# The sum over the states of a Mamba block, kept as [channel, token] or as [token, channel]

## The chip, the cores and the metric

The kernel runs as one program on the 8 cores of one Trainium2 chip. Each core takes two of the 16 batch elements and exchanges nothing with the others. The metric is the device time of the slowest core in microseconds (us).

## The reference

A picture of 96 x 96 is cut into 36 patches and projected to tokens of 192 channels; with a class token and 77 text tokens there are T = 114 tokens per element. Then comes a residual two-direction Mamba block and a residual attention block with three experts. The part that matters here is the Mamba block:

```python
xz = einsum('bld,ed->bel', layernorm(h), in_proj_w)      # 192 -> 2 x 384
xin, z = xz[:, :384], xz[:, 384:]
# for each direction (the second on the reversed sequence):
xc = silu(causal_conv4(xin) + conv_bias)
dt, B, C = ...                                            # projections of xc; 16 states
h_t = h_{t-1} * exp(dt_t * A) + dt_t * B_t * u_t          # u = xc, scan over the tokens
y_t = sum_n h_t[n] * C_t[n] + D * u_t                     # the sum over the states
out_d = y * silu(z)
h = h + einsum('bdl,od->blo', out_forward + out_backward, out_proj_w)
```

The gate is the same for both directions, so the kernel adds both y first and multiplies once by silu(z).

## The kernel before

Everything is in [channel, token] layout: the 384 inner channels are DK = 3 blocks of 128 partitions, and the free dimension holds NT = 228 tokens (two elements of 114). A whole-width tile is 128 x 684 (three blocks of 228).

**Head.** Patch projection, centring, the input projection, convolution on TensorE and VectorE, SiLU on ScalarE; x_proj and dt_proj give B, C and dt. `gate_proj(i)` projects one block of z, 128 x 228, as two float32 matmuls (the contraction over 192 is cut in two), so six in all: `gate_proj(0)` ahead of `x_proj(0)`, `gate_proj(1)` behind it, `gate_proj(2)` behind `dt_proj`. ScalarE turns them to silu(z) in `zs` (line 363 for the first, line 384 for the other two together).

**Loop.** 32 steps S (16 states in each of two directions), written out in pairs. For each step TensorE spreads the row B over the partitions (`spread_b`, a bfloat16 matmul into bank 4), VectorE forms the scan's input `bu` (line 557) and scans (line 570), ScalarE makes the decays `dA` (line 334) up to eight steps ahead, GpSimd multiplies the states by C to `hc` (line 293), and TensorE adds `hc` into PSUM with the identity as weights (`add`): one matmul of 228 columns for block 2 (bank `Y2` = 7) and one of 456 for blocks 0 and 1 (bank `Y01` = 6). A float32 matmul is two MATMUL rows in the trace. The `between` steps place other TensorE work into this loop: x_proj and dt_proj of the second direction, the D*u term (`skip`, pairs 5 to 7), the value weights (`wvp`) and the centring of the residual (`centre`, pairs 13 and 15). Semaphore `ysum` gives `hc` buffers back to GpSimd; there are four.

**Tail.** VectorE multiplies the last two states by C and adds them (lines 597 and 604); `add(LAST)` ends the sum; VectorE multiplies the PSUM sum by `zs` (line 610), block 2 first (`Y_ORDER`); TensorE projects each block out, two float32 matmuls per block (`woutc`); VectorE copies the result (line 614), and the layer norm and the attention block follow.

Every matmul of the helper `mm` has line 730; a transpose has line 982.

Of the kernel before, what the change touches and what calls it, by code (L numbers as in the profile page):

```python
# [13 lines left out]
ACT = mybir.ActivationFunctionType  # L14
# [43 lines left out]
def fusion_block(nc, pat_in, wtok_in, c96_in, txt_in, win_in, c128_in, wdt_in, wout_in, wqk_in, wvp_in, wg2_in,  # L58
                 qc_in, mask_in, back_in, out, c_rows):
    ctx = ExitStack()  # L60
    with ctx:
        def sb(name, shape, dtype=F32):
            return ctx.enter_context(nc.sbuf_tensor(name, shape, dtype))
# [51 lines left out]
        xc = sb("xc", [128, 2, DK, NT])  # L115
        zs = sb("zs", [128, DK, NT])
        rows = sb("rows", [64, 2, NT])
        cbc = sb("cbc", [128, 2, NS, NT])
# [21 lines left out]
        rscl = sb("rscl", [T, B, E])  # L140
        probT = sb("probT", [T, B, E, T])

# [5 lines left out]
        def bank(k, p=128, n=NT, at=0):  # L148
            return ps[0:p, k, at:at + n]
# [5 lines left out]

        B_ROW, PREP, Y01, Y2 = 4, 5, 6, 7

# [7 lines left out]

        def gate_bank(i):

            return bank(5) if i == 0 else bank(7, 128, NT, (i - 1) * NT)

# [9 lines left out]
        def taps_done(k, i):  # L179
# [6 lines left out]
                 "high0 mid0 low0 high1 mid1 low1 less0 less1 c_out c_in0 c_in1 c_in2 c_in3 negA0 negA diag "  # L186
                 "dtp xabs xexp xlog w w1 r dtv dtuv x1 spread bu dA hs hc hc_last ysum ysum_last skip zp zs "
                 "wvp wvo yg opc cenO sqO varO rstdO xnO qke g1e glp gm1 gm2 gex wmean woutc small vp q0 sc mx "
# [127 lines left out]
        def _(ac):  # L316
# [45 lines left out]
            ac.wait_ge(s["zp"], 1)  # L362
            ac.activation(zs[:, 0, :], gate_bank(0), ACT.Silu).then_inc(s["zs"], 1)
            ac.wait_ge(s["tap"], 5)
# [13 lines left out]
            for S in range(NS):  # L378
                decay(S)
                if S == ACT_AT["silu"]:  # L380

                    ac.preload_act_table(ACT.Silu)
                    ac.wait_ge(s["zp"], DK)
                    ac.activation(flat(zs[:, 1:DK, :]), bank(7, 128, 2 * NT), ACT.Silu).then_inc(s["zs"], 1)
                    for i in range(CONV_POOL):
                        ac.wait_ge(s["cv1"], i + 1)
                        ac.activation(xc[:, 1, i, :], bank(5 + i), ACT.Silu, bias=cb[:, 1, i:i + 1]).then_inc(s["xcs"], 1)
                    ac.preload_act_table_set(SETS)
# [29 lines left out]
            for S in range(NS, STEPS):  # L418
                decay(S)
                if S in ACT_AT["wvo"]:  # L420

                    e = ACT_AT["wvo"].index(S)
                    ac.wait_ge(s["wvp"], e + 1)
                    ac.activation(flat(wvo[:, e, :, :]), bank(PREP, CP + 1, CK * C), ACT.Copy).then_inc(s["wvo"], 1)  # L424

            for m in range(CK):
# [45 lines left out]
        def _(ve):  # L472
# [134 lines left out]
            ve.wait_ge(s["zs"], 2)  # L607
            for i in Y_ORDER:
                ve.wait_ge(s["ysum_last"], 2 if i < 2 else 1)
                ve.tensor_tensor(zs[:, i, :], bank(Y01, 128, NT, i * NT) if i < 2 else bank(Y2), zs[:, i, :], ALU.mult)\  # L610
                  .then_inc(s["yg"], 1)
            for m in range(CK):
# [115 lines left out]
        def _(pe):  # L728
# [23 lines left out]

            def gate_proj(i):
                in_proj(DK + i, gate_bank(i), xnA).then_inc(s["zp"], 1)

# [30 lines left out]
            def add(S):  # L786

                if S < LAST - 1:
                    pe.wait_ge(s["hc"], S + 1)
                if S == 0:  # L790
                    pe.wait_ge(s["zs"], 2)
                    pe.wait_ge(s["xcs"], 2 * DK)
                for n, (y, i0, i1) in enumerate(((bank(Y2), 2, DK), (bank(Y01, 128, 2 * NT), 0, 2))):
                    if S == LAST:
                        pe.wait_ge(s["hc_last"], n + 1)
                    last = mm(y, ident, hc[:, S % NHC, i0 * NT:i1 * NT], S == 0, S == LAST, skip_group_check=True)
                    if S == LAST:
                        last.then_inc(s["ysum_last"], 1)
                if S < LAST - 1:
                    last.then_inc(s["ysum"], 1)  # L800
# [41 lines left out]
            for i in range(DK):  # L842
                dt_proj(0, i, bank(DT_BANK[i]))
            gate_proj(2)

# [11 lines left out]
            def between(at):  # L857
# [20 lines left out]
                if at in PE_AT["skip"]:  # L878

                    i = PE_AT["skip"].index(at)  # L880
                    if i == 0:
                        pe.wait_ge(s["diag"], 1)
                    for d in range(2):
                        mm(bank(Y01, 128, NT, i * NT) if i < 2 else bank(Y2), diagD[:, DK * d + i, :], xc[:, d, i, :],
                           False, False, skip_group_check=True)
                if at in PE_AT["wvp"]:
# [25 lines left out]
            add(LAST)  # L912

            pe.wait_ge(s["woutc"], CK)
            for n, k in enumerate(Y_ORDER):
                pe.wait_ge(s["yg"], n + 1)
                for m in range(CK):
                    last = mm(bank(CEN[m], CM), woutc[:, k, m, :], zs[:, k, :], False, n == DK - 1, skip_group_check=True)
                    if n == DK - 1:
                        last.then_inc(s["opc"], 1)  # L920
# [166 lines left out]
```

## Time and profile before

| | us |
|---|---|
| device time, median of 3 runs (lowest, highest) | 135.82 (135.75, 137.57) |
| span of the profiled execution, slowest core (core 6) | 134.0 |
| spans of the eight cores | 129.4 to 134.0 |
| busy: TensorE, VectorE, GpSimd, ScalarE | 104.2, 103.8, 69.0, 66.9 |

The span is counted from the first to the last instruction of the slowest core. Of the profiled execution no device time stands beside its span; the median is 1.8 us longer, which is what lies around the instructions. Times below are from the span's start on core 6. PE is TensorE, PEld its weight loads, DVE VectorE, ACT ScalarE, POOL GpSimd. The granted clock is 1.00 at 2.4 GHz and 0.50 at 1.2 GHz.

### The profile page before, as it was taken

The page shows a single profiled execution, that of the slowest core. Times are in us where ns is not written, and L with a number is a line of the kernel's source. Part 1 is how long each engine was busy: PE and PEld are TensorE (multiplying, and loading weights), DVE is VectorE, ACT ScalarE, POOL GpSimd, SP SyncE. Part 2 cuts the span into 40 slices and gives each one's busy share as a digit, 9 for nine tenths or more (in the row PEclk, how much of TensorE's full clock was granted, in tenths as well). Part 3 has the DMA queues.
Part 4 walks back from the last instruction along what each step waited for, and adds up shares of the span by engine and source line. Part 5 has one row for each costly group of instructions (what it writes and reads, how often), then busy time and mean ns, then how long its engine had stood idle before and what let it go on. Part 6 is the DMA issues. An engine that isn't in the chain of part 4 may idle for free. (4 is left out here: it accounts for less than half of the span.)

```text
span 134.0 us, 1398 instructions; the slowest of 8 cores (129.4 to 134.0 us)
## 1 busy us (share of the span) xinstructions
PE 104.2 (78%) x420; PEld 72.3 (54%) x420; DVE 103.8 (77%) x153; ACT 66.9 (50%) x167; POOL 69.0 (51%) x64
## 2 busy tenths in 40 slices
PE   6799998996128886959376969998856585999993
PEld 2387868885026344526245635654444262686992
DVE  0011729529999999999999999999999998445951
ACT  3001180882999893999119605279950000274820
POOL 7004637007545866886979886688668730030000
PEclk9999999999965899999997797799999999999999
DMA  3995000066950189000000000000000000000002
GB/s 108 192 296 171 0 0 0 0 148 112 279 252 2 11 135 419 0 0 0 2 0 0 5 0 0 0 0 0 0 0 0 0 0 0 0 0 7 0 0 52
DMA packets 3381, 7.34 MB, mean 55 GB/s; under 512 B 1439, under 2 KB 2433, under 8 KB 3118
## 3 DMA queue, kind: packets, MB, share of 16 engines
q1 hardware_dynamic: 3374, 7.26, 19.9%
q8 instruction: 3, 0.05, 0.2%
q14 instruction: 4, 0.03, 0.1%
HBM read 7.05 MB, written 0.20 MB: 54 GB/s over the span
## 5 line engine op out<-in xcount | busy, mean ns | idle before, releaser
L293 POOL TENSOR_TENSOR hc<-hs,cbc 128x684 f32<-128x684 f32 x30 | 49.9, 1683 | 18.7 <-DVE hs L570 15.0
L570 DVE TENSOR_TENSOR_SCAN hs<-dA,ps 128x684 f32<-128x684 f32 x32 | 48.7, 1558 | 0.2
L730 PE MATMUL ps<-hc,c 128*128 128x228 f32 (+1 forms) x124 | 42.9, 490 | 1.5 <-DVE hc L604 1.5
L334 ACT ACTIVATE dA<-dt,negA 128x226 f32<-128x226 f32 x96 | 37.3, 472 | 8.5 <-DVE dt L588 5.7
L730 PEld LDWEIGHTS ps<-hc,c 128*128 128x128 f32 x124 | 24.5, 207 | 10.5 <-issue 7.0
L557 DVE TENSOR_TENSOR ps<-dtu,ps 128x684 f32<-128x684 f32 x32 | 26.1, 855 | 0.0
L730 PE MATMUL ps<-b_parts,sel 128*128 128x228 bf16 x32 | 6.3, 281 | 20.5 <-DVE ps L557 19.1
L730 PEld LDWEIGHTS ps<-b_parts,sel 128*128 128x128 bf16 x32 | 2.1, 101 | 30.9 <-DVE ps L557 25.7
L428 ACT ACTIVATE sq<-cenA 96x228 f32<-96x228 f32 x2 | 0.8, 393 | 17.3 <-DVE cenA L614 17.3
L251 POOL TENSOR_TENSOR diagC<-c 128x512 f32<-128x512 f32 x3 | 3.1, 1037 | 8.8 <-DMA c<-in_c 8.8
L730 PE MATMUL ps<-hT,c 96*96 96x228 f32 (+1 forms) x16 | 5.2, 480 | 2.5 <-DVE ps L557 1.9
L730 PE MATMUL ps<-xin,diagC 128*128 128x228 f32 (+3 forms) x24 | 6.7, 436 | 0.6 <-DVE xin L505 0.6
L344 ACT ACTIVATE sq<-cenA 96x228 f32<-96x228 f32 x2 | 0.8, 392 | 11.8 <-DVE cenA L489 11.8
L311 POOL TENSOR_TENSOR xnO<-cenA,rstd 96x456 f32<-96x456 f32 x1 | 1.1, 1149 | 10.6 <-ACT rstd L321 10.6
L476 DVE TENSOR_TENSOR hT<-c 96x4 f32<-96x4 f32 x1 | 0.2, 161 | 8.1 <-DMA c<-in_c 8.1
L730 PEld LDWEIGHTS ps<-xin,diagC 128*128 128x128 f32 x24 | 5.4, 238 | 1.6 <-issue 1.2
L424 ACT ACTIVATE wvo<-ps 97x384 f32<-97x384 f32 x3 | 1.5, 490 | 9.6 <-PE ps L730 9.6
L281 POOL TENSOR_TENSOR spl<-spl,spw 128x228 f32<-128x228 f32 x3 | 2.0, 667 | 7.6 <-DVE spw L535 7.6
L730 PEld LDWEIGHTS ps<-hT,c 96*96 96x96 f32 (+1 forms) x16 | 3.3, 221 | 4.0 <-issue 3.3
L730 PE MATMUL ps<-cenA,win 96*128 96x228 f32 x12 | 5.1, 595 | 0.0
L730 PEld LDWEIGHTS ps<-pat,wtok 128*96 128x96 f32 x24 | 3.9, 279 | 1.7 <-issue 1.7
L730 PE MATMUL ps<-pat,wtok 128*96 128x72 f32 x24 | 4.1, 369 | 0.8 <-DMA wtok<-in_wtok 0.8
(155 smaller groups left out, 154.4 us busy)
## 6 DMA issues: line engine op xcount, KB each, us to landing
cbc<-c_rows SPq DMA_DIRECT2D x2, 1596.0 KB, 8.5
wtok<-in_wtok SPq DMA_DIRECT2D x2, 288.0 KB, 5.1
win<-in_win SPq DMA_DIRECT2D x2, 288.0 KB, 7.4
c<-in_c SPq DMA_DIRECT2D x1, 522.0 KB, 7.9
cbc<-c_rows SPq DMA_DIRECT2D x2, 228.0 KB, 4.7
wqk<-in_wqk SPq DMA_DIRECT2D x1, 312.0 KB
wvp<-in_wvp SPq DMA_DIRECT2D x1, 289.5 KB
wout<-in_wout SPq DMA_DIRECT2D x1, 288.0 KB, 7.7
```

The costliest lines, as they stand in the source:

```text
L251: gp.tensor_tensor(dst, ident.rearrange("p (o n) -> p o n", o=1).to_broadcast([128, n, 128]), src.rearrange("p (a o) -> p a o", o=1).to_br ...
L281: gp.tensor_tensor(spl[:, i, :], spl[:, i, :], spw[:, i, :], ALU.subtract).then_inc(s["u"], 1)
L293: gp.tensor_tensor(hc[:, S % NHC, :].rearrange("p (i n) -> p i n", i=DK), hs[:, S % NHS, :].rearrange("p (i n) -> p i n", i=DK), cbc[:, d, ...
L311: gp.tensor_tensor(xnO[0:CP, :, :], cenO[0:CP, :, :], rstd[0:CP, :].rearrange("p (o n) -> p o n", o=1).to_broadcast([CP, CK, NT]), ALU.mult)\
L334: ac.activation(bt(dA[:, d, n % NDA, i * NT:(i + 1) * NT])[:, :, lo:hi], bt(dt[:, d, i, :])[:, :, lo:hi], ACT.Exp, scale=negA[:, d, i, n:n ...
L344: ac.activation(sq[:, m, :], cenA[0:CP, m, :], ACT.Square).then_inc(s["sqA"], 1)
L424: ac.activation(flat(wvo[:, e, :, :]), bank(PREP, CP + 1, CK * C), ACT.Copy).then_inc(s["wvo"], 1)
L428: ac.activation(sq[:, m, :], cenO[0:CP, m, :], ACT.Square).then_inc(s["sqO"], 1)
L476: ve.tensor_tensor(h4[:, :, :, 0], cls.rearrange("p (k o) -> p k o", o=1).to_broadcast([CP, CK, B]), pos[:, :, 0:1].to_broadcast([CP, CK, ...
L557: ve.tensor_tensor(bu(S).rearrange("p (i n) -> p i n", i=DK), dtu[:, d, :, :], b_row(S).rearrange("p (o n) -> p o n", o=1).to_broadcast([1 ...
L570: ve.tensor_tensor_scan(o, a, b_, 0.0, op0=ALU.mult, op1=ALU.add).then_inc(s["hs"], 1)
L730: return pe.matmul(o, w, x, start=start, stop=stop, **kw)
```

## The change

y and z are kept as [token, channel], 114 partitions x 384, one PSUM bank for each element b.

- `gate_proj(b)` now has the tokens as weights and 384 columns of `win` as moving data: two matmuls of 384 columns for each of two elements. The third `gate_proj`, behind dt_proj, is gone. ScalarE writes silu(z) to `zT`, one 114 x 384 activation for each element.
- `add(S)`: six transposes (block x element) instead of two matmuls. Each has `hc`, 128 x 114, as weights and the identity, 128 columns, as moving data, and adds into PSUM in transpose mode.
- `skip`: per block and direction two matmuls with `xc` as weights and 128 columns of `diagD`, instead of one with 228.
- Tail: two multiplications of 114 x 384 by `zT` instead of three of 128 x 228; six transposes back (`back_bank`); VectorE copies block 2 (128 x 228), ScalarE blocks 0 and 1 (128 x 456); then the same output projection.
- `probT` takes the place of a tile that is no longer read; it moves no work.

```diff
+        def gate_bank(b):
+            return bank((5, 7)[b], T, DI)
+        BACK = (0, 1)
+        def back_bank(i, at, n):
+            return bank(BACK[0], 128, n, i * NT + at) if i < 2 else bank(BACK[1], 128, n, at)
+        def y_block(b, i):
+            return bank(Y[b], T, 128, 128 * i)
...
-            ac.activation(zs[:, 0, :], gate_bank(0), ACT.Silu).then_inc(s["zs"], 1)
+            ac.activation(zT[:, 0, :], gate_bank(0), ACT.Silu).then_inc(s["zs"], 1)
...
-                    ac.activation(flat(zs[:, 1:DK, :]), bank(7, 128, 2 * NT), ACT.Silu).then_inc(s["zs"], 1)
+                    ac.activation(zT[:, 1, :], gate_bank(1), ACT.Silu).then_inc(s["zs"], 1)
...
+            ac.wait_ge(s["back_t"], B * DK)
+            ac.activation(flat(zs[:, 0:2, :]), bank(BACK[0], 128, 2 * NT), ACT.Copy).then_inc(s["yg"], 1)
...
-            for i in Y_ORDER:
-                ve.wait_ge(s["ysum_last"], 2 if i < 2 else 1)
-                ve.tensor_tensor(zs[:, i, :], bank(Y01, 128, NT, i * NT) if i < 2 else bank(Y2), zs[:, i, :], ALU.mult)\
-                  .then_inc(s["yg"], 1)
+            for b in range(B):
+                ve.wait_ge(s["ysum_last"], b + 1)
+                ve.tensor_tensor(zT[:, b, :], bank(Y[b], T, DI), zT[:, b, :], ALU.mult).then_inc(s["ygT"], 1)
+            ve.wait_ge(s["back_t"], B)
+            ve.tensor_copy(zs[:, 2, :], bank(BACK[1])).then_inc(s["yg2"], 1)
...
-            def gate_proj(i):
-                in_proj(DK + i, gate_bank(i), xnA).then_inc(s["zp"], 1)
+            def gate_proj(b):
+                for k in range(CK):
+                    last = mm(gate_bank(b), xnA[0:CP, k, b * T:(b + 1) * T], win[:, k, DI:2 * DI], k == 0, k == CK - 1)
+                last.then_inc(s["zp"], 1)
...
-                for n, (y, i0, i1) in enumerate(((bank(Y2), 2, DK), (bank(Y01, 128, 2 * NT), 0, 2))):
-                    if S == LAST:
-                        pe.wait_ge(s["hc_last"], n + 1)
-                    last = mm(y, ident, hc[:, S % NHC, i0 * NT:i1 * NT], S == 0, S == LAST, skip_group_check=True)
-                    if S == LAST:
-                        last.then_inc(s["ysum_last"], 1)
+                for i in Y_ORDER:
+                    if S == LAST:
+                        pe.wait_ge(s["hc_last"], 1 if i == 2 else 2)
+                    for b in range(B):
+                        last = mm(y_block(b, i), hc[:, S % NHC, i * NT + b * T:i * NT + (b + 1) * T], ident,
+                                  S == 0 and i == Y_ORDER[0], S == LAST, is_transpose=True, skip_group_check=True)
+                        if S == LAST and i == Y_ORDER[-1]:
+                            last.then_inc(s["ysum_last"], 1)
...
-            gate_proj(2)
...
-                        mm(bank(Y01, 128, NT, i * NT) if i < 2 else bank(Y2), diagD[:, DK * d + i, :], xc[:, d, i, :],
-                           False, False, skip_group_check=True)
+                        for b in range(B):
+                            mm(y_block(b, i), xc[:, d, i, b * T:(b + 1) * T], diagD[:, DK * d + i, :],
+                               False, False, skip_group_check=True)
...
+            for i in Y_ORDER:
+                for b in range(B):
+                    pe.wait_ge(s["ygT"], b + 1)
+                    pe.transpose(back_bank(i, b * T, T), zT[:, b, 128 * i:128 * (i + 1)], ident[0:T, 0:T])\
+                      .then_inc(s["back_t"], 1)
+
             pe.wait_ge(s["woutc"], CK)
             for n, k in enumerate(Y_ORDER):
-                pe.wait_ge(s["yg"], n + 1)
+                pe.wait_ge(s["yg2"] if n == 0 else s["yg"], 1)
```

## Rows read from the trace of the kernel before

**Rows 1.** The slowest core: span and granted TensorE clock.

```profile
core 6: 134.0 us, clock 0.949
```

**Rows 2.** Stretches of 2 us in the scan: busy time per engine, granted clock (PEclk).

```profile
38.00:40.00 2.00, 0.72 (x3) 0.69 (x4) 1.90 (x3) 1.97 (x4) 1.41 (x1) 0.50 0.48 204
...
70.00:72.00 2.00, 0.33 (x3) 0.36 (x4) 2.00 (x3) 2.00 (x6) 1.96 (x2) 0.97 0.00 0
72.00:74.00 2.00, 2.00 (x7) 1.79 (x6) 2.00 (x2) 2.00 (x6) 2.00 (x2) 0.50 0.00 0
74.00:76.00 2.00, 2.00 (x6) 1.30 (x6) 2.00 (x4) 1.71 (x5) 2.00 (x2) 0.68 0.00 0
...
100.00:102.00 2.00, 1.97 (x7) 0.84 (x5) 2.00 (x2) 0.00 (x0) 1.92 (x2) 1.00 0.00 0
```

**Rows 3.** Chain of waits by time, the end: start us, us, what.

```profile
112.43 3.52 PE ps L730 x14
...
116.42 1.48 PE ps L730 x6
...
119.87 1.92 PE ps L730 x10
```

**Rows 4.** Groups by line and form: busy us, mean ns of one, idle before.

```profile
L570 DVE TENSOR_TENSOR_SCAN hs<-dA,ps 128x684 f32<-128x684 f32 x32 | 48.7, 1558 | 0.2
...
L557 DVE TENSOR_TENSOR ps<-dtu,ps 128x684 f32<-128x684 f32 x32 | 26.1, 855 | 0.0
...
L610 DVE TENSOR_TENSOR zs<-ps,zs 128x228 f32<-128x228 f32 x3 | 1.1, 392 | 0.7 <-PE ps L730 0.7
...
L982 PE MATMUL ps<-c,prob 114*114 114x114 f32 x6 | 1.0, 271 | 0.0
...
L720 DVE COPY vo<-ps 114x384 f32<-114x384 f32 x1 | 0.6, 552 | 0.0
...
L402 ACT ACTIVATE dt<-ps 128x456 f32<-128x456 f32 x1 | 0.6, 550 | 2.2 <-PE ps L730 2.2
```

**Rows 5.** Timeline, the end of the loop: start us, us, [idle before <-releaser].

```profile
103.02 0.37 PE L730 MATMUL ps<-b_parts,sel 128*128 128x228 bf16 x2 [1.05 <-DVE ps L557]
...
103.23 2.48 PE L730 MATMUL ps<-hc,c 128*128 128x228 f32 x8
...
105.84 1.62 DVE L557 TENSOR_TENSOR ps<-dtu,ps 128x684 f32<-128x684 f32 x2
107.37 3.03 DVE L570 TENSOR_TENSOR_SCAN hs<-dA,ps 128x684 f32<-128x684 f32 x2
...
111.98 0.94 DVE L604 TENSOR_TENSOR hc<-hc 128x228 f32<-128x228 f32 x2
```

**Rows 6.** Timeline, the head, rows before the first scan.

```profile
23.58 1.18 PE L730 MATMUL ps<-xnA,win 96*128 96x228 f32 x4
...
24.60 1.32 PE L730 MATMUL ps<-xc,c 128*128 128x228 f32 x6
...
25.75 0.94 PE L730 MATMUL ps<-xnA,win 96*128 96x228 f32 x4
...
27.30 1.13 ACT L371 ACTIVATE spe<-ps 128x228 f32<-128x228 f32 x3 [0.47 <-PE ps L730]
...
29.57 0.28 DVE L535 TENSOR_SCALAR spw<-spe 128x228 f32<-128x228 f32 x1
```

**Rows 7.** Timeline, the tail, the gate, the output projection and a later transpose group.

```profile
113.84 2.47 PE L730 MATMUL ps<-zs,woutc 128*97 128x228 f32 x12
114.05 0.70 DVE L610 TENSOR_TENSOR zs<-ps,zs 128x228 f32<-128x228 f32 x2 [0.46 <-PE ps L730]
...
128.35 0.46 PE L982 MATMUL ps<-c,prob 114*114 114x114 f32 x3
```

**Rows 8.** Timeline of TensorE: the spread ahead of the fall at 71.9 us.

```profile
71.67 0.39 PE L730 MATMUL ps<-b_parts,sel 128*128 128x228 bf16 x2 [2.19 <-DVE ps L557]
```

**Rows 9.** Timeline, TensorE at the lower clock: x_proj of the second direction.

```profile
39.63 2.51 PE L730 MATMUL ps<-xc,c 128*128 128x228 f32 x6
```

More of the change, by code:

```diff
@@ L116, in fusion_block @@
         zs = sb("zs", [128, DK, NT])
+        zT = sb("zT", [T, B, DI])
         rows = sb("rows", [64, 2, NT])
@@ L140, in fusion_block @@
         rscl = sb("rscl", [T, B, E])
-        probT = sb("probT", [T, B, E, T])
+        probT = wtok[0:T].rearrange("p k c -> p (k c)")[:, 0:B * E * T].rearrange("p (b e t) -> p b e t", b=B, e=E)
         cenO, scaled, fin, rstdS, q0 = cenA, tap, hT, spe[:, 0, :], spr[0:HD, 0, :]
@@ L154, in bu @@
             return line[:, (S % NBU) * 1024:(S % NBU) * 1024 + NTD]
-        B_ROW, PREP, Y01, Y2 = 4, 5, 6, 7
+        B_ROW, PREP, Y = 4, 5, (6, 7)
         def b_row(S):
@@ L164, in fusion_block @@
         SCORES, VALUES, PROB_T, MIX = (0, 1), ((6, 7), (2, 5)), (4, 3), ((0, 6), (1, 2))
-        def gate_bank(i):
-            return bank(5) if i == 0 else bank(7, 128, NT, (i - 1) * NT)
+        def gate_bank(b):
[5 more added lines that the diff above has]
+            return bank(Y[b], T, 128, 128 * i)
         def bt(x):
@@ L186, in fusion_block @@
                  "high0 mid0 low0 high1 mid1 low1 less0 less1 c_out c_in0 c_in1 c_in2 c_in3 negA0 negA diag "
-                 "dtp xabs xexp xlog w w1 r dtv dtuv x1 spread bu dA hs hc hc_last ysum ysum_last skip zp zs "
+                 "dtp xabs xexp xlog w w1 r dtv dtuv x1 spread bu dA hs hc hc_last ysum ysum_last yg2 ygT back_t skip zp zs "
                  "wvp wvo yg opc cenO sqO varO rstdO xnO qke g1e glp gm1 gm2 gex wmean woutc small vp q0 sc mx "
@@ L382, in _ @@
                     ac.preload_act_table(ACT.Silu)
-                    ac.wait_ge(s["zp"], DK)
-                    ac.activation(flat(zs[:, 1:DK, :]), bank(7, 128, 2 * NT), ACT.Silu).then_inc(s["zs"], 1)
+                    ac.wait_ge(s["zp"], B)
+                    ac.activation(zT[:, 1, :], gate_bank(1), ACT.Silu).then_inc(s["zs"], 1)
                     for i in range(CONV_POOL):
```

## The prediction

> **What bounds the kernel now.** First the span and the clock: the profiled core takes 134.0 us at a mean granted clock of 0.949 [rows 1]; the median of the runs, 135.82, is 1.8 longer, and I add every difference to 135.82. Then the stretches of 2 us: in the loop VectorE is busy for the whole of a stretch, 2.00 of 2.00 [rows 2]. Its scan waits 0.2 us in all, its input product 0.0 over 32 steps each [rows 4]. So the loop, from about 36 to 110 us, is VectorE's, and a pair takes 4.5 us (products from 105.84, scans to 110.40 [rows 5]). TensorE needs less: in the pair from 103.02 the spread takes 0.37 and two `add`s 2.48, and it then waits for VectorE's next product [rows 5]. The reader is to see that the large TensorE share of the page is no bound in this stage. Last the chain of waits: from 112.43 it runs through TensorE, VectorE and ScalarE in turn [rows 3]. There is no slack: what is added to the tail is added to the time.
>
> **Loop.** Two `add`s per pair (eight MATMUL rows, 2.48) become twelve transposes. The only transposes in the trace are of 114 columns, three in 0.46 us [rows 7]; one alone takes 0.27 [rows 4], so the next ones follow at (0.46 - 0.27) / 2 = 0.10, one row each. Twelve take 1.2 to 1.4. TensorE saves about 1.1 us per pair, 17 us in all, and none of it is on the path: VectorE is what hides it, worth 0. The skip term has more rows, 24 of 128 columns for 12 of 228, about 0.3 us more over three pairs, hidden in the same way. At the lower clock twelve transposes take up to 2.4 and the spread 0.6, together 3.0 of 4.5; with the skip about 4.7, in pairs that also hold extra VectorE work, and four `hc` buffers stand between. dt_proj of the second direction comes later by under 1 us at half rate; ScalarE's decays are several steps ahead. I take 0; bounds 0 to +0.5.
>
> **Head.** `gate_proj(0)` runs from 23.58, ahead of x_proj, `gate_proj(1)` from 25.75 [rows 6]. Six rows of 228 columns take 1.32, four 0.94 [rows 6], so one more costs 0.19, and one of 384 columns 0.32: four take 1.28 for 0.76, +0.5 for each element. x_proj starts 0.5 later and its inputs are there; dt_proj would start 1.0 later, less the short wait for the copied rows that it has now: I take 0.8. ScalarE's Abs at 27.30, which waits for TensorE, goes to 28.1; the three end 1.13 later, at 29.2 for 28.4 now, and the first Exp, of the same width, at about 29.6. Against that, `gate_proj(2)`, 0.9, is gone from behind dt_proj, so the subtraction that VectorE works on ahead of this comes no later than now. VectorE's next step needs the first Exp and starts at 29.57 today [rows 6]; it would at 29.6. The longer SiLU (114 x 384; an activation of 128 x 456 takes 0.55 [rows 4]) is over before the later Abs, which hides it; without that cover it would cost 0.2. GpSimd's subtractions behind Exp and Ln may slip too, and VectorE has other steps ahead of their results. I take 0. If the later Abs is not covered it costs 0.8; if the freed place alone counts, -0.4.
>
> **Tail, at full clock.** The last sum of `hc` ends at 111.98 + 0.94 = 112.92 [rows 5], and four transposes wait for it. Weight load to third result is about 0.51 (0.27 + 0.20 + a load of 0.05), so element 0's multiplication starts at 113.5. At 114 x 384 it lies between 0.39 at 228 columns and 0.86 at 684; a copy of its shape took 0.55 [rows 4], which I take. Two in a row save 0.08, as the two of line 610 do (0.70 for 2 x 0.39 [rows 7, 4]): end 114.5. TensorE's new wait for it holds back the whole output projection, and nothing else is queued. The second transpose of block 2 is done 0.35 later, 114.9; VectorE's copy of 128 x 228 takes 0.39: 115.3; the first output matmul follows 0.15 after, 115.5. Before it started at 113.84 [rows 7]. That is **+1.6**, bounds 1.3 to 2.0 from the two ends of the multiplication. ScalarE's copy of the other blocks (128 x 456: 0.55 [rows 4]) starts once the other four are back, 115.3, and ends at 115.85; block 2's four matmuls run to 116.25 and hide it, 0.4 to spare.
>
> **Tail, the clock.** TensorE fell to 0.50 at 71.9 us (0.97 in the mean of 70 to 72 is 1.88 us at 1.00 and the rest at 0.50) and returned at 75.3 (0.68 from 74 to 76) [rows 2]. Ahead of the fall it had stood 2.19 us, waiting for VectorE's product [rows 8]; at the lower clock it then worked without a gap (2.00 of 2.00), and that ended it. With 1.1 us less work, a pair's gap grows from 1.6 to some 2.8 us at full clock, longer than the one ahead of that fall, in every pair. At half rate there is still 1.5 us of gap, and the work without a gap that brought the clock back is missing. So I expect the clock to stay at 0.50 nearly from the first fall (38 to 40 is at 0.50 [rows 2]) into the tail. Six float32 rows of x_proj take 2.51 at 0.50 [rows 9] and 1.32 at 1.00 [rows 6], a factor of 1.9. On the path that means: both groups of transposes together +0.5 (bounds 0, if loads set the pace, and 0.8, the full factor). Then the output projection, two rows of the next projection, the variance and the rest follow almost without a gap, which brings the clock back: after 3.4 us, as from 71.9 to 75.3, or, as a bound of mine, twice that, 6.8. Half of this is lost: 1.5 to 3.4, I take 2.5, towards the middle, since the slowest of eight cores counts.
>
> The Trainium skill (TensorE: Matmul & The Clock Gate, Part 4: PE-mode transpose) speaks against the change: it says that transposes do not count as TensorE activity in the way matmuls do, so that the full clock doesn't engage for them. By that the clock would stay low through every pair, and the time be the 140.4 below; if the trace's matmuls and transposes count alike, the first rival's return in the last pairs is open, at 137.4. The trace before shows no stretch of transposes long enough to decide.
>
> **Sum.** 0 (head) + 0 (loop) + 1.6 + 0.5 + 2.5 = +4.6: 135.82 + 4.6 = **140.4 us**, 3.4% slower. Own range of this case: 139.0 (1.3 + 0.3 + 1.5) to 142.0 (2.0 + 0.8 + 3.4).
>
> **Rivals.**
> 1. *The clock is full at the tail* (0.19). Place: the last pairs. It decides if the centring in pairs 13 and 15 and the transposes together, at half rate, leave no gap up to 112, so that the clock returns there as it did at 75.3. Price then only the longer tail: 135.82 + 1.6 = 137.4, +1.2%, within what a measurement can tell. For: TensorE's clock was 1.00 from 100 on [rows 2]. Against: the gap in each pair. Not slower by the 2% bound.
> 2. *The transposes don't run as one row* (0.04): as plain float32 matmuls of two rows, twelve take 2.6 per pair, as the adds did, and the clock behaves as now; ten transposes on the tail's path cost 0.04 to 0.1 more each, 137.4 + 0.6 = 138.0. Against: line 982's three have three rows [rows 7].
> 3. *The clock stays low through the tail* (0.08), until the scores. Of the chain's pieces 3.52, 1.48 and 1.92 [rows 3] the projection part (2.5), the variance (1.2) and the last (1.9) would nearly double: 1.6 + 0.5 + 5.3 = +7.4, 143.2. For: short waits for VectorE and ScalarE between them. Against: 72 to 74, where such work restored it.
> 4. *A gain* (0.02): the freed TensorE lets the head start 0.4 earlier and the tail's gate overlaps; it would need more than the 1.6 of the tail, for which I find no place.
>
> **How the numbers follow.** Forecast 0.67, rivals 0.19, 0.04, 0.08, 0.02. A measurement of this kernel tells about 2%, 2.7 us, from no change: slower is above 138.5, where the forecast's whole own range and rival 3 lie: 0.67 + 0.08 = 0.75; within 2% rivals 1 and 2 and part of the last: 0.22; faster 0.03. The range from 137.2 (rival 1 with a small gain in the head) to 142.0 leaves out rival 3 and the gain.
>
> **What would show it.** PEclk at 0.50 in most slices from 38 us to the tail, and 1.00 again within 7 us of the output projection's start; loop pairs still of 4.5 us with VectorE at 2.00; `add` rows of line 730 at 0.10 (full) or up to 0.2 (half) apart; the first output matmul 3.0 us behind the last `hc` sum, for 0.92 now; ScalarE's copy ended before block 0's matmul. The prediction is wrong if the clock is at 1.00 when the tail begins, if VectorE shows idle time in the loop ended by TensorE, or if the head moves by over 0.5.

## The result and the profile after

The changed kernel takes 138.80 us, the median of 4 runs (137.74 to 139.72), beside 135.78 for the kernel before on the same chip (4 runs, 135.33 to 137.57): a ratio of 1.0265 with an interval of 1.0184 to 1.0347, so between 2.5 and 4.7 us more. That it is slower is clear of the noise; whether by more than 2% is not. Here and below, medians are over all runs, while ratios and intervals leave out the runs that fell into a slower state of the chip.

The profiled run took 137.74 us. Two of its cores (core, span, mean granted clock), of which core 7 is the slowest; they answer to [rows 1]:

```profile
core 1: 133.3 us, clock 0.846
...
core 7: 135.9 us, clock 0.837
```

The mean clock is lower on every core: 0.798 to 0.859, for 0.872 to 0.949 before. The slowest of eight cores hides much, since the cores start their work at different moments. So I cut every core's trace at four events: the first gate matmul, VectorE's first input product, the end of the last sum of `hc`, the end of the last copy into `hT`. In us:

| | head, to the first input product | loop, to the last sum of `hc` | last sum to first output matmul | from there to VectorE's copy of its result | tail, last sum to last copy |
|---|---|---|---|---|---|
| before, 8 cores | 12.19 to 12.94, mean 12.70 | 77.02 to 77.05; core 2 78.39 | 0.92 | 2.12 to 2.13 | 19.03 to 19.04 |
| after, cores 0, 2, 3, 4, 6, 7 | 12.09 to 13.05 | 77.03 to 77.07 | 2.81 to 3.16 | 3.60 to 4.12 | 22.76 to 23.25 |
| after, cores 1 and 5 | 13.26, 13.48 | 77.04, 77.05 | 3.01, 3.02 | 2.17, 2.18 | 21.17, 21.19 |

The mean of the head is 12.70 in both kernels. So the loss is the tail's: +4.0 us on six cores (23.0 for 19.04), +2.1 on two, +3.5 in the mean. The scan's groups by line (busy us, mean ns of one, idle before), which answer to [rows 4], show the loop untouched:

```profile
L584 DVE TENSOR_TENSOR_SCAN hs<-dA,ps 128x684 f32<-128x684 f32 x32 | 48.7, 1559 | 0.2
...
L745 PE MATMUL ps<-c,hc 128*114 128x128 f32 x186 | 30.9, 326 | 2.6 <-DVE hc L618 2.5
...
L571 DVE TENSOR_TENSOR ps<-dtu,ps 128x684 f32<-128x684 f32 x32 | 26.1, 856 | 0.0
```

The scan still waits 0.2 us in all and the input product 0.0. The second line is the new one, the transposes in place of the sums; of the program's 192 the trace has 186.

Core 7 at stretches of 2 us (PE, PEld, DVE, ACT, POOL busy, then the granted clock; 1.00 is 2.4 GHz, 0.50 is 1.2), as in [rows 2]:

```profile
50.00:52.00 2.00, 2.00 (x8) 1.40 (x7) 2.00 (x2) 0.69 (x2) 1.12 (x1) 0.50 0.48 204
...
58.00:60.00 2.00, 1.69 (x16) 1.69 (x17) 2.00 (x3) 2.00 (x4) 0.79 (x2) 1.00 0.00 0
...
100.00:102.00 2.00, 1.13 (x6) 1.10 (x7) 2.00 (x3) 0.00 (x0) 1.21 (x1) 0.50 0.00 0
...
104.00:106.00 2.00, 0.55 (x3) 0.53 (x4) 2.00 (x3) 0.00 (x0) 2.00 (x4) 0.87 0.00 0
106.00:108.00 2.00, 1.74 (x15) 1.41 (x13) 2.00 (x2) 0.00 (x0) 0.13 (x1) 1.00 0.00 0
108.00:110.00 2.00, 0.00 (x0) 0.00 (x0) 1.97 (x4) 0.00 (x0) 0.00 (x0) 1.00 0.00 0
110.00:112.00 2.00, 1.08 (x6) 0.60 (x6) 1.30 (x4) 0.00 (x0) 0.00 (x0) 0.84 0.00 0
112.00:114.00 2.00, 1.91 (x7) 1.44 (x8) 0.88 (x3) 0.21 (x1) 0.00 (x0) 0.50 0.00 0
...
118.00:120.00 2.00, 1.95 (x10) 1.21 (x9) 0.49 (x2) 0.82 (x3) 0.00 (x0) 0.96 0.00 0
```

The reader is to see three things. The clock changes back and forth: 0.50 at 50 us, 1.00 at 58, 0.50 at 100, 1.00 at 106. TensorE then stands for the whole of 108 to 110, with the clock still at 1.00. And it falls at 111.3, in the stretch from 110 to 112 (0.84 in its mean), just as the tail begins, and is back at 118.2.

The timeline of core 7 at the same place (start us, us, then the instruction; in brackets the idle time before and what ended it); it answers to [rows 5, 7]:

```profile
100.87 0.56 PE L745 MATMUL ps<-b_parts,sel 128*128 128x228 bf16 x2 [1.08 <-DVE ps L571]
...
101.22 2.77 PE L745 MATMUL ps<-c,hc 128*114 128x128 f32 x12
...
105.45 0.98 PE L745 MATMUL ps<-hT,c 96*97 96x228 f32 x4 [1.46 <-DVE ps L571]
...
106.27 1.48 PE L745 MATMUL ps<-c,hc 128*114 128x128 f32 x12
...
109.82 0.94 DVE L618 TENSOR_TENSOR hc<-hc 128x228 f32<-128x228 f32 x2
...
110.27 1.19 PE L745 MATMUL ps<-c,hc 128*114 128x128 f32 x6 [2.53 <-DVE hc L618]
...
111.47 1.02 DVE L624 TENSOR_TENSOR zT<-ps,zT 114x384 f32<-114x384 f32 x2 [0.70 <-PE ps L745]
...
112.08 1.68 PE L936 MATMUL ps<-c,zT 114*128 114x114 f32 x6 [0.61 <-DVE zT L624]
...
113.03 0.40 DVE L626 COPY zs<-ps 128x228 f32<-128x228 f32 x1 [0.54 <-PE ps L936]
...
113.57 4.79 PE L745 MATMUL ps<-zs,woutc 128*97 128x228 f32 x12
113.79 0.55 ACT L438 ACTIVATE zs<-ps 128x456 f32<-128x456 f32 x1 [16.79 <-PE ps L936]
117.70 0.40 DVE L629 COPY cenA<-ps 97x228 f32<-97x228 f32 x1 [4.27 <-PE ps L745]
```

Twelve transposes take 1.48 us at the full clock and 2.77 at half. Between the last sum of `hc` and the output projection there are now four pieces of work, each on another engine than the one ahead of it, where there were two (the sum in PSUM and the first of three multiplications): transposes, the two multiplications (1.02), transposes back, a copy (0.40). The first output matmul starts at 113.57, 2.81 behind the last sum's end at 110.76. Then the twelve output matmuls take 4.79 for the 2.47 of [rows 7], at half the clock, and VectorE's copy waits 4.27 for them. The chain of waits has a piece of 4.62 there, for what was part of one of 3.52 in [rows 3] (start, length, engine and tile):

```profile
112.54 1.21 PE ps L936 x5
113.75 4.62 PE ps L745 x12
...
118.40 0.41 DVE cenA L629
```

On core 1 the clock was low when the tail began and came back at 110.9, so the same matmuls ran at full rate there (timeline of core 1):

```profile
113.16 2.52 PE L745 MATMUL ps<-zs,woutc 128*97 128x228 f32 x12 [0.19 <-DVE zs L626]
...
115.34 0.78 DVE L629 COPY cenA<-ps 97x228 f32<-97x228 f32 x2 [2.32 <-PE ps L745]
```

### The profile page after: what moved, and what is told of

It is laid out like the page before. It is cut to its first block and busy times, and to the rows that moved or that the text cites. A ratio compares the mean times of both kernels' runs of the same rounds, so it can differ in the third digit from the quotient of the medians.

```text
span 135.9 us, 1551 instructions; the slowest of 8 cores (133.1 to 135.9 us)
## 1 busy us (share of the span) xinstructions
PE 93.6 (69%) x496; PEld 73.1 (54%) x496; DVE 104.4 (77%) x153; ACT 68.0 (50%) x168; POOL 69.5 (51%) x64
## 5 line engine op out<-in xcount | busy, mean ns | idle before, releaser
L745 PE MATMUL ps<-c,hc 128*114 128x128 f32 x186 | 30.9, 326 | 2.6 <-DVE hc L618 2.5
L745 PEld LDWEIGHTS ps<-c,hc 128*114 128x114 f32 x186 | 27.0, 165 | 5.4 <-DVE hc L618 3.1
L745 PE MATMUL ps<-b_parts,sel 128*128 128x228 bf16 x32 | 6.9, 304 | 29.1 <-DVE ps L571 28.0
L438 ACT ACTIVATE zs<-ps 128x456 f32<-128x456 f32 x1 | 0.6, 552 | 16.8 <-PE ps L936 16.8
L745 PE MATMUL ps<-hT,c 96*96 96x228 f32 (+1 forms) x16 | 3.7, 362 | 2.3 <-DVE ps L571 1.5
L355 ACT ACTIVATE sq<-cenA 96x228 f32<-96x228 f32 x2 | 0.8, 395 | 8.5 <-DVE cenA L503 8.5
L745 PE MATMUL ps<-zs,woutc 128*97 128x228 f32 x12 | 4.8, 586 | 0.0
L745 PE MATMUL ps<-warm 128*128 128x512 bf16 x8 | 3.6, 631 | 1.3 <-POOL warm L245 1.3
L745 PE MATMUL ps<-wvo,xnO 97*114 97x192 f32 x24 | 4.4, 334 | 0.0
L629 DVE COPY cenA<-ps 97x228 f32<-97x228 f32 x2 | 0.8, 396 | 4.6 <-PE ps L745 4.6
```

The source lines that it names most:

```text
L745: return pe.matmul(o, w, x, start=start, stop=stop, **kw)
```

## The experiments

The theory at this point: the loss is the longer way through the tail, some 2 us, and TensorE's clock, low at the tail because the loop now leaves TensorE idle, 1.6 to 2.1 us more. The rivals: the tail is slow for another reason than the clock; the low clock in the loop costs time of its own; transposes, as such, do not bring the clock up, however many there are.

### e1_fill_end: hold the clock up to the tail

Ordinary float32 matmuls of the identity, into an unused part of PSUM, keep TensorE at work in the last pairs:

```diff
+            def fill(n, bk=7, at=DI):
+                for _ in range(n):
+                    mm(ps[:, bk, at:at + 128], ident, ident, False, False, skip_group_check=True)
...
                     add(S - 2)
+                    if pair >= 11:
+                        fill(3)
...
                     add(S - 1)
+                    if pair >= 11:
+                        fill(3)
             add(LAST)
+            fill(3, 2, 0)
```

> The changed kernel with TensorE kept busy from pair 11 on: three extra float32 matmuls of 128 columns (identity by identity, into unused columns of bank 7) after each sum from pair 11 to the end, and three behind the last sum, into bank 2. Theory: the clock at the end costs 1.6 to 2.1 us of the tail. Then the granted clock is 1.00 through the tail on all cores, the stretch from the end of the last hc sum to the end of the last copy is about 21.1 us on every core (before 19.04, changed kernel 21.2 to 23.3), and the ratio to the kernel before falls from 1.0265 to about 1.015. Rival: the clock does not matter there and the turn of the layout costs all of it: the stretch stays at 22.8 to 23.3 and the ratio at 1.025.

Measured: 138.26 us (4 runs) beside 136.13, a ratio of 1.0137, interval 1.0073 to 1.0201. The tail is 20.84 or 20.85 on all eight cores. The timeline of core 5, TensorE:

```profile
113.35 1.19 PE L745 MATMUL ps<-c,hc 128*114 128x128 f32 x6 [1.20 <-DVE hc L618]
114.38 0.83 PE L745 MATMUL ps<-c 128*128 128x128 f32 x6
115.16 1.17 PE L946 MATMUL ps<-c,zT 114*128 114x114 f32 x6
116.52 2.52 PE L745 MATMUL ps<-zs,woutc 128*97 128x228 f32 x12 [0.19 <-DVE zs L626]
```

The tail was expected at 21.1. What follows: with the clock at full the whole tail costs 20.84 - 19.04 = 1.80 us more than before, the same on every core. That is the price of the longer way, and the rest of the loss, up to 2.4 on a core, is the clock's. This is read from the tails: the intervals of the two ratios, 1.0073 to 1.0201 here and 1.0184 to 1.0347 for the changed kernel, overlap, so the device times alone do not show it. On three cores the filling made the loop 0.3 us longer (77.35 to 77.38), with VectorE waiting 0.23 us for TensorE in one pair: it is not free.

### e2_plain_add: the same sums as ordinary matmuls

```diff
-                                  S == 0 and i == Y_ORDER[0], S == LAST, is_transpose=True, skip_group_check=True)
+                                  S == 0 and i == Y_ORDER[0], S == LAST, skip_group_check=True)
```

> The changed kernel with the sums as ordinary float32 matmuls (hc as weights, identity as moving data) instead of transposes; the layout and the turn stay. Two rows per sum instead of one, so a pair's two sums take about 2.6 us at full clock, as in the kernel before. Theory (it is TensorE's lower load that lets the clock fall ahead of the tail): the mean granted clock returns to 0.90 or more, the tail is about 21.4 us on most cores (0.3 more than at full clock with transposes, for four of two rows each), the loop stays at 77.0; ratio about 1.015. Rival (the layout's longer tail alone): 23 us and 1.025 or more. A second rival, that transposes as a kind do not count as activity, expects the same clock as the theory here; it differs in what the changed kernel's own pairs of transposes show.

Measured: 138.32 us (4 runs), ratio 1.0133, interval 1.0062 to 1.0204. The low clock lasts 10.2 us in the loop of every core, for 29.7 to 37.8 with transposes and 13.7 to 26.4 before; mean granted clock 0.922 to 0.961; tail 21.20 to 21.22 on all eight, output projection at full rate. TensorE of core 6 at the end:

```profile
101.54 2.79 PE L745 MATMUL ps<-c,hc 128*114 128x128 f32 x24
...
110.75 1.67 PE L745 MATMUL ps<-c,hc 128*114 128x128 f32 x12 [1.23 <-DVE hc L618]
...
114.28 2.52 PE L745 MATMUL ps<-zs,woutc 128*97 128x228 f32 x12 [0.19 <-DVE zs L626]
```

Twelve sums are 24 rows here and take 2.79 us at the full clock, 1.9 times the 1.48 of the transposes. What follows: with the layout and its longer tail left as they are, a change in the form of the sum is enough to hold the clock up; e7 below asks whether by its duration or by its mode. With the clock held the longer sums cost 0.37 us on the path (first output matmul 3.05 behind the last sum, for 2.68 in e1).

### e3_fill_loop: the clock in the middle of the loop

The same filling in pairs 2 to 10 in place of the last five, and none behind the last sum; the lines are set against those of e1.

```diff
-                    if pair >= 11:
+                    if 2 <= pair <= 10:
```

> The changed kernel with the same extra matmuls in pairs 2 to 10 alone. Theory: VectorE sets the loop, so a full clock there gives nothing: from the first scan input to the last hc sum 77.0 us as in both kernels, mean granted clock higher by some 0.08, and the tail as in the changed kernel (21.2 to 23.3 by core). Rival: the loop's low clock costs something, and the loop or the total gets shorter by 0.5 us or more.

Measured, one run: 140.38 us. The low clock in the loop falls to 13.7 to 19.4 us, the loop stays at 77.04 to 77.07 on every core, and the tail is 22.94 to 23.20 on seven cores and 21.18 on one. The time, of a single run, is above the four of the changed kernel; its slowest core starts its gate matmuls at 23.76, where the profile of the changed kernel has 18.96 to 21.00. What follows from the stages: in the changed kernel a low clock in the middle of the loop costs nothing, and holding it up there gives nothing; only the clock at the tail does.

### e4_no_turn: the turn taken out

The output projection reads another tile of the same shape once the gate's multiplications are done, so the gate is computed and not used; the transposes back and the two copies are left out.

```diff
-            ac.wait_ge(s["back_t"], B * DK)
-            ac.activation(flat(zs[:, 0:2, :]), bank(BACK[0], 128, 2 * NT), ACT.Copy).then_inc(s["yg"], 1)
...
-                    pe.transpose(back_bank(i, b * T, T), zT[:, b, 128 * i:128 * (i + 1)], ident[0:T, 0:T])\
-                      .then_inc(s["back_t"], 1)
...
-                pe.wait_ge(s["yg2"] if n == 0 else s["yg"], 1)
+                pe.wait_ge(s["ygT"], B)
...
-                    last = mm(bank(CEN[m], CM), woutc[:, k, m, :], zs[:, k, :], False, n == DK - 1, skip_group_check=True)
+                    last = mm(bank(CEN[m], CM), woutc[:, k, m, :], xc[:, 0, k, :], False, n == DK - 1, skip_group_check=True)
```

> The changed kernel without the turn: the six transposes back and the two copies are left out, and the output projection reads a tile of the convolution instead of the gated y, behind the same two gate multiplications. Theory: the copy of block 2 (0.40) and one transpose ahead of it with its waits (0.5 to 0.7) go from the path, so from the last hc sum to the first output matmul it is 1.9 us for 2.8 to 3.2 now and 0.92 before; the rest of the tail depends on the clock as before, the whole tail 20.1 to 22.3. Rival: the gate's two long multiplications with the four transposes ahead of them are the cost and the turn is hidden: 2.8 or more stays.

Measured, one run: 138.47 us; first output matmul 2.08 to 2.22 us behind the last sum, where 1.9 was expected; tail 22.28 to 22.57 on six cores, 20.39 on the two where the clock was back in time. TensorE of core 6, where the last sum of `hc` ends at 112.24:

```profile
111.75 1.65 PE L740 MATMUL ps<-c,hc 128*114 128x128 f32 x6 [2.54 <-DVE hc L615]
114.47 4.65 PE L740 MATMUL ps<-xc,woutc 128*97 128x228 f32 x12 [1.06 <-DVE zT L621]
```

What follows: the transposes back and the copy are 0.7 to 0.9 us of the path (2.81 - 2.08 on cores where the clock fell just behind the last sum, 3.16 - 2.22 where it was low throughout). The larger part of the longer way to the output projection, 1.16 to 1.30 over the 0.92 of before, is there without them, at the lower clock: the first four transposes, and a gate whose two long multiplications must both end, where before the first of three short ones sufficed.

### e6_before_idle: the kernel before, with an idle TensorE

This is the kernel before, with no transpose in it: its sums of steps 24 to 29 take 4 columns each, so most of those steps' contribution is left out.

```diff
+IDLE = 24
...
+                    if IDLE <= S < LAST - 1:
+                        last = mm(y[:, 0:4], ident, hc[:, S % NHC, i0 * NT:i0 * NT + 4], False, False, skip_group_check=True)
+                        continue
```

> The kernel before with less TensorE work ahead of its own tail: in steps 24 to 29 the sum takes in 4 columns of each matmul's 228 or 456, so most of six states is left out of y. Theory: the clock falls ahead of the tail without any transpose, and the tail of 19.04 us grows by 2 to 2.5, to 21.0 to 21.5, on cores where it stays low (the output projection 4.1 us for 2.12 from its first matmul to VectorE's copy). Rival: a low clock at the tail costs the old kernel nothing that ScalarE and VectorE do not hide: 19.0 to 19.3.

Measured, one run: 138.22 us; tail 20.37 to 20.92 on all eight cores, for 19.04; low clock in the tail 2.5 to 3.7 us; first output matmul 1.95 behind the last sum, for 0.92. TensorE of core 0, then its clock:

```profile
108.44 2.65 PE L731 MATMUL ps<-hc,c 128*128 128x228 f32 x4 [1.52 <-DVE hc L605]
110.88 3.21 PE L731 MATMUL ps<-zs,woutc 128*97 128x228 f32 x12
```

```profile
108.00:110.00 2.00, 1.56 (x3) 1.18 (x4) 1.25 (x3) 0.00 (x0) 0.00 (x0) 0.50 0.00 0
...
112.00:114.00 2.00, 2.00 (x10) 1.44 (x8) 0.26 (x1) 0.00 (x0) 0.00 (x0) 0.91 0.00 0
```

What follows: less work for TensorE in the last pairs is enough by itself to lower the clock at the tail and to cost 1.3 to 1.9 us. I had expected 2.0 to 2.5, too much: the clock had fallen 10 to 13 us ahead of the last sum's end and came back 2.5 to 3.7 behind it, where on six cores of the changed kernel it fell between 4.2 ahead and 0.6 behind, and came back 6.1 to 7.4 behind.

### e7_double_t: twice the transposes

Each transpose of steps 1 to 30 is made twice, the second time into an unused part of the bank.

```diff
+                        if 0 < S < LAST:
+                            last = mm(bank(Y[b], T, 128, DI), hc[:, S % NHC, i * NT + b * T:i * NT + (b + 1) * T],
+                                      ident, False, False, is_transpose=True, skip_group_check=True)
```

> The changed kernel with every transpose of steps 1 to 30 done twice, the second time into unused columns of the same bank. TensorE is then as long at work per pair as with the ordinary float32 sums (which had the lower clock for 10.2 us of the loop, the changed kernel for 30 to 38). Theory from the rows (transposes count like matmuls for the time they take, and it is the shorter work per pair that lets the clock fall): 10 to 14 us in the loop, full clock at the tail, tail 20.7 to 21.2 us on every core. Rival, the rule that transposes do not count as activity: the clock is low for 30 us or more, as in the changed kernel, and the tail 22.8 to 23.3 on most cores.

Measured, one run: 137.85 us. A pair's 24 transposes take 2.79 us, the time of the 24 rows in e2; the low clock in the loop is 9.8 to 12.4 us, around the 10.2 of e2; mean granted clock 0.910 to 0.962. The tail is 20.84 or 20.85 on five cores, inside what I had expected for all, but 22.52, 22.53 and 23.31 on the other three. Core 4, one of these, TensorE and then the clock:

```profile
104.68 2.79 PE L745 MATMUL ps<-c,hc 128*114 128x128 f32 x24
108.70 1.19 PE L745 MATMUL ps<-c,hc 128*114 128x128 f32 x6 [1.23 <-DVE hc L618]
110.50 1.68 PE L939 MATMUL ps<-c,zT 114*128 114x114 f32 x6 [0.61 <-DVE zT L624]
112.00 4.85 PE L745 MATMUL ps<-zs,woutc 128*97 128x228 f32 x12
```

```profile
108.00:110.00 2.00, 1.08 (x6) 0.59 (x6) 1.26 (x4) 0.00 (x0) 0.00 (x0) 1.00 0.00 0
110.00:112.00 2.00, 1.49 (x7) 1.08 (x7) 1.31 (x3) 0.00 (x0) 0.00 (x0) 0.54 0.00 0
```

What follows: transposes keep the clock in the loop as ordinary sums of the same duration do, so it was the nearly halved time of the sums and not their mode that lowered it. And a filled loop alone does not make the tail safe: around the last sum TensorE stands 1.23 and 0.61 us on every core, and on three the clock fell behind that: 0.98 us after the last sum's end on core 4, and 2.84 and 2.86 after it on cores 0 and 3, where the output projection had just begun. Why on these three and not on the other five is not shown. e1, which also fills behind the last sum, has it on none.

### e5_gate2_late and e8_gate2_fill: the head's gain without the turn

The changed kernel has one gate matmul group less between dt_proj and the spreads. e5 gives this to the kernel before, by moving that group behind the first spreads.

```diff
-            gate_proj(2)
...
             spread_b(1)
+            gate_proj(2)
```

> The kernel before with one move: the third gate projection goes from behind dt_proj to behind the first two spreads, where TensorE has nothing to do for some 5 us. Theory on the head: what made the changed kernel's head shorter (12.43 us from the first gate matmul to the first scan input on most cores, for 12.93 on most cores before) is the freed place ahead of the subtraction that VectorE waits for; then it is 12.4 or less here too, the loop 77.0 and the tail 19.04 stay, and the time falls by 0.5 us, ratio 0.996. Rival: the shorter head came from the wider gate matmuls or the different order of ScalarE's work; then 12.9 stays and the ratio is 1.000.

Measured: head 11.15 to 12.27 us for 12.70, but the loop is 77.73 to 78.37 on four of the eight cores, where 77.0 was expected on all. Over all its runs it takes 136.07 (12) beside 136.03 (17), no difference seen. Two of the twelve, 132.92 and 134.03, lie below all 17 of the kernel before (135.46 to 138.00); neither was profiled, so why is not known, and the ratio on record, 0.981 (0.974 to 0.988), rests on these two alone and is not used. In the profiled run VectorE waits in the loop. Core 5, TensorE and VectorE:

```profile
51.93 2.65 PE L730 MATMUL ps<-hc,c 128*128 128x228 f32 x4
...
55.56 2.65 PE L730 MATMUL ps<-hc,c 128*128 128x228 f32 x4
...
58.01 0.59 PE L730 MATMUL ps<-b_parts,sel 128*128 128x228 bf16 x2
...
58.63 1.65 DVE L557 TENSOR_TENSOR ps<-dtu,ps 128x684 f32<-128x684 f32 x2 [1.21 <-PE ps L730]
```

At half the clock one `add` takes 2.65 us, and the pairs that also hold dt_proj of the second direction are more than TensorE can do in a pair; the next spread is late and VectorE stands 1.21 us. The kernel before has the same stall on its core 2 (loop 78.39), with 1.24 us at the same line, and e6, which shares this part of the loop, has a wait of 0.70 on its core 1 (loop 77.85). Core 2 of the kernel before:

```profile
57.15 1.65 DVE L557 TENSOR_TENSOR ps<-dtu,ps 128x684 f32<-128x684 f32 x2 [1.24 <-PE ps L730]
```

On core 5 of e5 the clock fell between 50 and 52 (0.65 in the mean). e8 therefore adds four matmuls at the end of pair 2 and two at the end of pair 3:

```diff
+                for _ in range({2: 4, 3: 2}.get(pair, 0)):
+                    mm(ps[:, 7, 256:384], ident, ident, False, False, skip_group_check=True)
```

> The kernel before with the third gate projection moved as in the run of that move alone, and four extra float32 matmuls of 128 columns (identity by identity, into unused columns of bank 7) at the end of pair 2 and two at the end of pair 3. Theory: on half the cores the move alone gave back its gain in pairs 3 and 4, where the clock falls in TensorE's gap at 48 to 52 us and the ordinary sums at half rate take longer than VectorE's pair (loop 77.7 to 78.4 for 77.05). With the gap filled the clock stays up there, the loop is 77.05 on all cores, head and loop together 88.2 to 89.5, and the time falls below both kernels: ratio about 0.992. Rival: the clock falls all the same (then the extra matmuls at half rate make the stall longer, loop 78.5 to 79.5) and nothing is won, ratio 1.000 or more.

Measured: 134.48 us (12 runs, 133.60 to 135.17) beside 135.58 (17 runs), ratio 0.9922, interval 0.9885 to 0.9959. Loop 77.03 to 77.05 on all eight, head 11.15 to 12.06, tail 19.04. The clock of core 5 in e5, then of core 1 in e8, which is at 1.00 from 48 to 60:

```profile
54.00:56.00 2.00, 2.00 (x4) 0.93 (x4) 2.00 (x3) 0.33 (x1) 0.86 (x1) 0.50 0.00 0
```

```profile
54.00:56.00 2.00, 0.90 (x3) 0.16 (x1) 2.00 (x3) 2.00 (x4) 2.00 (x2) 1.00 0.00 0
```

What follows: this version is 0.4 to 1.2% faster than the kernel before, a small gain, and it is so without the change, by the two things the change brought along: an earlier first scan and no stall in the loop. How the gain divides between them was not measured.

### e9_after_again: the changed kernel beside e8

No edit.

> The changed kernel once more, for the spread of its stretches over the cores: loop 77.0 to 77.1 on all, tail 21.2 on the cores where the clock returns within 1 us of the last hc sum, 22.8 to 23.3 on the others; head 12.4 where ScalarE's SiLU of the first two blocks comes late, 13.0 to 13.5 where the gate matmuls run at half rate.

Measured: 138.13 and 140.93 us. Only its stages are read; they repeat those of the first profile: loop 77.02 to 77.06, tail 22.96 to 23.04 on six cores and 21.19 on two.

## Why the prediction was right or wrong

The direction held, and 138.80 lies in the stated range of 137.2 to 142.0, though just below the 139.0 given as the lower end of the forecast's own case (whose terms, 1.3 + 0.3 + 1.5, add up to 138.9). The size, +3.0 for +4.6, was 1.6 us too large. One step of the reasoning failed, the clock in the loop, and one term that was built on it, the dense work of the tail, was mis-sized. Most cores met a low clock at the tail all the same, but in another way than was reasoned; so far the number was luck.

- **The loop: 0.** It held. The loop is 77.02 to 77.05 on seven cores before and 77.03 to 77.07 on all eight after, and twelve transposes with their spread, 3.12 us at half rate (100.87 to 103.99), fit into a pair. One thing was missed in the other direction: at half rate the ordinary sums can stop VectorE (core 2 of before, four cores of e5), and the transposes are short enough that this happened on no core of the changed kernel. That is 1.36 us on one core of eight, 0.16 in the mean.
- **The head: 0, bounds -0.4 to +0.8.** The means are equal in the first pair of profiles, 12.70. Over all 56 cores of seven profiles that have the new gate matmuls it is 12.51, over 16 cores of two profiles with the old ones 12.71, so -0.2 is nearer. On core 0 of either kernel, counted from the first gate matmul, ScalarE's Abs comes 0.36 later after the change, where 0.8 was predicted; the cast at line 546 (532 before), on which VectorE's next steps wait, comes 0.34 earlier and the first scan's input 0.50 earlier (12.43 for 12.93). So the freed place counted for more than the later Abs on such a core. On cores 1, 5 and 7, whose first four gate matmuls met the low clock (2.41 to 2.77 us for 1.45), the head is 13.05 to 13.48.
- **The longer tail at full clock: +1.6.** It is +1.80 (e1). The multiplications took what was predicted, 1.02 for both; the first one starts 0.71 behind the last sum, where 0.58 was reckoned. ScalarE's copy was hidden, as said.
- **Transposes at half rate: +0.5.** On the four cores where both groups ran at half rate (2, 3, 6, and all but the start on 4), the first output matmul came 3.16 behind the last sum, for 2.68 at the full clock in e1: +0.48.
- **The clock in the loop: failed.** The step was that the clock would "stay at 0.50 nearly from the first fall" into the tail, since at half rate a gap of 1.5 us would be left and "the work without a gap that brought the clock back is missing". The gap is there: 1.46 us ahead of 105.45. But the clock came back again and again all the same; over the loop it was low for 30 to 38 us of 77, not nearly throughout. On core 7 it returned at 104.5, 0.5 us behind 3.12 us of spread and transposes without a gap. That such a stretch is enough is not shown: on core 5 TensorE worked without a gap from 106.20 to 110.57, and the clock stayed low until 112.5 (its mean is 0.50 from 106 to 112).

```profile
106.20 1.81 PE L745 MATMUL ps<-hT,c 96*97 96x228 f32 x4 [2.05 <-DVE ps L571]
107.80 2.77 PE L745 MATMUL ps<-c,hc 128*114 128x128 f32 x12
```

- **How the low clock came to the tail.** It was a late fall, not the first one. On cores 0, 4 and 7 the clock fell within 0.6 us of the end of the last sum, behind the 2.53 us for which TensorE stands there; on cores 2, 3 and 6 some 4 us ahead of it. On cores 1 and 5 it had fallen 9 us ahead, and was back 0.8 and 1.0 us behind it. The prediction names a clock at 1.00 when the tail begins as a sign that it is wrong: on cores 0 and 7, the second of them the slowest of all, the clock was at 1.00 at the last sum's end and fell 0.4 and 0.6 us later. e6 and e7 show both ways: low from the pairs before, or fallen at the tail. What decides on which cores it falls there stays open.
- **The dense work of the tail at low clock: +2.5, on all cores.** This term was mis-sized. From the first output matmul to VectorE's copy it cost 1.5 to 2.0 us on six cores (3.60 to 4.12 for 2.13), the mean 1.73, plus up to 0.3 later on; on cores 1 and 5, where the clock came back within 1 us of the last sum, it cost 0.05. The 2.5 stood for 5 us at the low clock behind the first output matmul. On those six cores the clock was low for 6.1 to 6.8 us of the tail, but came back 2.9 to 4.6 us behind the first output matmul.

The Trainium skill (TensorE: Matmul & The Clock Gate, Part 4: PE-mode transpose) says that transposes do not count as TensorE activity in the way matmuls do and that the full clock does not engage for them. For these float32 transposes the runs differ: 24 transposes per pair left the clock as 24 rows of ordinary sums did, low for 9.8 to 12.4 us of the loop beside 10.2, where twelve left it low for 29.7 to 37.8. By the measurement it is the little time they take that lowered the clock, not that they are transposes.

**What the sum comes to.** On core 4, for example: 1.80 + 0.48 + 1.70 = 3.98, and its tail is 23.02 for 19.04 (the 1.70 is 3.87 - 2.17, its way from the first output matmul to VectorE's copy beside that of e1). Over the eight cores the mean is 0 (head) - 0.16 (loop) + 3.50 (tail), and with a start 0.40 earlier in this profile the mean end of the last copy moves from 129.62 to 132.57, +2.95. The device's +3.0 is that of the slowest core. Why it is not nearer to the 4.0 of most cores is settled in part only: two cores of eight are 2 us less hit, the cores' gate work starts between 18.4 and 23.6 us in these two profiles, and which core is slowest differs from run to run; that the remainder is this scatter was not tested.

Of the rivals, the first (clock full at the tail, +1.6) is what e1 made, and what cores 1 and 5 nearly had (tail +1.80 and +2.1). The second did not occur: a transpose is one row, 1.48 us for twelve; e2 made its case, and the longer sums cost 0.37 of the path where 0.6 was reckoned. The third did not occur either: the clock was back 7.4 us after the last sum at the latest (core 7, 118.2). The fourth was right on the head, in part, and wrong on the tail.

## What to carry to other kernels

Time taken from an engine that is not the bound buys nothing and can cost: where its stage ends in a serial tail, ask what the clock will be when the tail begins, and look at TensorE's work and gaps right ahead of it and in its first microseconds, not at the loop's mean. A layout that saves work inside the loop is paid for in the tail, here 1.80 us at the full clock for four transposes, two longer multiplications, transposes back and a copy, and that price can be read from rows beforehand. When such a change loses, look for what it moved on the way: the earlier first scan and the absent stall, made by themselves, gained 0.8%.

## What the runs showed of the hardware

- Float32 transposes take about half the time of ordinary float32 matmuls of the same shape, 1.48 us for twelve beside 2.79. For TensorE's clock in this loop they counted by the time they take, as those do: 9.8 to 12.4 us of low clock with 24 in a pair, 10.2 with the ordinary ones, 29.7 to 37.8 with twelve.
- A fall of the clock can meet the first matmuls behind a gap: on core 7 it was 1.00 throughout 108 to 110, while TensorE stood, and fell at 111.3, with TensorE at work again from 110.27. The profile of a pair that looks safe says little of the matmuls after it.
- A half clock can stop an engine that seems to have room: in the pairs with dt_proj two `add`s of 2.65 us at 0.50 made VectorE wait 1.21 to 1.24 us, in a loop where its scan otherwise waits 0.2 for the whole run.
